# One copy instead of two for the high half of the attention's values

### What is the reference?

```python
def _L0_attn_ref(x, wqkv, wo):
    qkv = jnp.einsum('bsh,hf->bsf', x, wqkv).reshape(b, s, 3, H, D)
    q, k, v = (qkv[:, :, 0], qkv[:, :, 1], qkv[:, :, 2])
    ...
    probs = jax.nn.softmax(logits + causal, axis=-1)
    ctx = jnp.einsum('bhqk,bkhd->bqhd', probs, v).reshape(b, s, H * D)
    return jnp.einsum('bsf,fh->bsh', ctx, wo)
...
h = _L0_tok_ref(x, L0_tok_W)
h = h + _L0_attn_ref(_layernorm(h, axis=-1), L0_attn_wqkv, L0_attn_wo)
h = h + _L0_ffn_ref(_layernorm(h, axis=-1), ...)
```

### What does the change do?

The two copies `value_high(n, 0)` in slot -4 and `value_high(n, 1)` in slot -3 become one instruction over both halves in slot -4. `value_low` moves from slot -2 to slot -3 and waits for one count of `vhi_ready` per unit instead of two.

```diff
-V_AT, VHIGH_AT, VLOW_AT = -5, (-4, -3), -2
+V_AT, VHIGH_AT, VLOW_AT = -5, -4, -3
...
-            def value_high(n, f):
+            def value_high(n):
                 act.wait_ge(v_ready, n + 1)
-                source = pair_ps[PAIR["v", n, 0] % 2][:, f, :].rearrange("p (t h d) -> p t h d", t=4, h=2)
-                nc.scalar.activation(v[:, 0, n % 2, 4 * f:4 * f + 4, :, 0:D], source, ACT.Copy).then_inc(vhi_ready, 1)
+                source = pair_ps[PAIR["v", n, 0] % 2][:, :, :].rearrange("p f (t h d) -> p (f t) h d", t=4, h=2)
+                nc.scalar.activation(v[:, 0, n % 2, :, :, 0:D], source, ACT.Copy).then_inc(vhi_ready, 1)
...
-                for f in range(2):
-                    if unit_at(g, VHIGH_AT[f]) is not None:
-                        value_high(unit_at(g, VHIGH_AT[f]), f)
+                if unit_at(g, VHIGH_AT) is not None:
+                    value_high(unit_at(g, VHIGH_AT))
...
             def value_low(n):
-                dve.wait_ge(vhi_ready, 2 * n + 2)
+                dve.wait_ge(vhi_ready, n + 1)
```

### Where does the old version spend its time?

One profiled execution on the slowest core, in us unless ns is written; L12 is line 12 of the kernel. 1 busy time (PEld: TensorE's weight loads), 2 busy tenths in 40 slices (PEclk: granted clock), 3 DMA queues, 4 the chain that ended last, 5 costly groups with the idle time before them and its releaser, 6 DMA issues. The chain is left out here.

```text
span 1064.8 us, 23861 instructions
## 1 busy us (share of the span) xinstructions
PE 852.9 (80%) x9133; PEld 608.3 (57%) x9133; DVE 665.7 (63%) x1011; ACT 535.7 (50%) x1183; POOL 599.1 (56%) x568
## 2 busy tenths in 40 slices
PE   1367696888888888888888888887419999999995
PEld 1133464556565665665665655664317777777773
DVE  5556585877779679679679679555763333333332
ACT  2115555657566666566566666667512333333331
POOL 6115565668578678678687687667022444333331
PEclk9678796999999999999999999899559999999998
DMA  4324333354434444344444344322696222222221
GB/s 148 99 81 130 112 92 108 98 140 121 128 113 133 114 122 134 113 124 133 111 125 134 101 136 124 104 71 89 242 401 242 41 41 45 46 42 41 41 36 20
DMA packets 82924, 119.08 MB, mean 112 GB/s; under 512 B 7840, under 2 KB 66336, under 8 KB 81664
## 3 DMA queue, kind: packets, MB, share of 16 engines
q1 hardware_dynamic: 74560, 105.22, 31.9%
q0 software_dynamic: 8256, 12.33, 6.4%
HBM read 73.29 MB, written 44.17 MB: 110 GB/s over the span
## 5 line engine op out<-in xcount | busy, mean ns | idle before, releaser
L375 POOL TENSOR_TENSOR probs<-p,probs 128x512 f16<-128x512 f32 (+3 forms) x384 | 387.5, 1026 | 199.6 <-ACT probs L426 193.9
L425 ACT ACTIVATE p<-st 128x512 f32<-128x512 f32 (+3 forms) x384 | 193.0, 503 | 205.7 <-PE st L569 124.4
L707 DVE TENSOR_REDUCE mx<-pair 128x2 f32<-128x1024 f32 (+1 forms) x192 | 181.3, 953 | 94.3 <-PE pair L547 90.5
L426 ACT ACTIVATE probs<-st 128x512 f16<-128x512 f32 (+3 forms) x384 | 194.4, 508 | 0.0
L564 PE MATMUL st<-stack 128*128 128x512 f16 (+3 forms) x384 | 130.8, 341 | 48.0 <-ACT probs L426 47.5
L544 PE MATMUL pair<-stack 128*128 128x512 f16 (+3 forms) x384 | 108.4, 346 | 55.1 <-DVE v L695 19.5
L1113 PE MATMUL bank<-w_experts,x_halves 128*128 x936 | 148.3, 316 | 0.7 <-ACT x_halves L997 0.7
L966 POOL DMA_INDIRECT out<-work,slot_token x39 | 61.6, 1579 | 154.6 <-DVE work L1265 154.6
L584 PEld LDWEIGHTS ctx<-v,probs 128*128 128x128 f16 x3456 | 127.5, 100 | 24.1 <-issue 6.3
L584 PE MATMUL ctx<-v,probs 128*128 128x65 f16 x3456 | 137.4, 197 | 3.9 <-DVE v L695 2.0
L566 PE MATMUL st<-aug 65*128 65x512 f16 (+3 forms) x384 | 130.5, 340 | 0.0
(11 more groups left out here) (148 smaller groups left out, 1296.0 us busy)
## 6 DMA issues: line engine op xcount, KB each, us to landing
part<-wexp SPq DMA_DIRECT2D x64, 272.0 KB, 3.3
w_split<-part SPq DMA_DIRECT2D x64, 272.0 KB, 2.6
w_experts<-w_split SPq DMA_DIRECT2D x8, 2176.0 KB, 19.2
qk_rows<-high SPq DMA_DIRECT2D x32, 256.0 KB, 2.4
qk_rows<-low SPq DMA_DIRECT2D x32, 256.0 KB, 2.5
stack<-qk_rows SPq DMA_DIRECT2D x32, 256.0 KB, 3.6
stack<-qk_rows SPq DMA_DIRECT2D x64, 128.0 KB, 3.5
aug<-qk_rows SPq DMA_DIRECT2D x32, 256.0 KB, 4.4
```

The costliest lines, as they stand in the source:

```text
L375: nc.gpsimd.tensor_tensor(p16[1][:, s // NPC, c:c + w], p32[:, s % RING, 0:w], p16[0][:, s // NPC, c:c + w], ALU.subtract).then_inc(plo_do ...
L425: nc.scalar.activation(p32[:, s % RING, 0:w], st_ps[s % 2][:, 0:w], ACT.Exp)
L426: nc.scalar.activation(p16[0][:, s // NPC, c:c + w], st_ps[s % 2][:, 0:w], ACT.Exp).then_inc(st_free, 1)
L707: nc.vector.reduce_max(mx[:, :, hf].rearrange("p (h q) -> p h q", h=2)[:, :, qt], pair_ps[PAIR["max", n, i] % 2][:, :, 0:w], AX.X).then_in ...
```

### How fast was the old version?

| | |
|---|---|
| time, median of 3 runs | 1071.66 us (1066.69 to 1071.85) |
| the profiled execution: its own time, its span | 1066.57 us, 1064.8 us |
| busy PE, PEld | 852.9 us (80%), 608.3 us (57%) |
| busy DVE, ACT, POOL | 665.7 us (63%), 535.7 us (50%), 599.1 us (56%) |
| mean granted TensorE clock | 0.915 |
| high copies of the values (L417) | 32, median 608 ns |
| low values (L695) | 16, median 1227 ns |

### Did it help?

The edit saved 1.4% of the run time.

The changed kernel takes 1055.25 us (median of 4 runs, 1051.45 to 1057.74), the kernel before 1070.51 us (median of 4, 1066.69 to 1071.85). The ratio is 0.986, with a 95% interval of 0.9818 to 0.9902: a gain of 15.3 us. Of seven executions of the kernel before that were taken beside the last experiment, one took 2172.46 us; the ratios use fast runs alone and leave it out.

The account below looks back on a forecast made before the run. Bound: TensorE, stopping only for short waits, 19.5 us of them for VectorE's low values. 16 units x 0.73 us = 11.7 us, less about a tenth, is 10.5 us: 1071.7 - 10.5 = 1061.2 us, range 1053 to 1068.

Parts of the forecast that it names:

- The chain of waits: Per unit in attention: next scores start 0.45 us later, yet VectorE's low values remain TensorE's last wait before the second maximum piece.
- The gain per unit: Second maximum piece of each unit could start at 431.12 instead of 431.85, 0.73 us gained.
- The number of units: The attention's gain was counted in 16 units of 0.73 us each, 11.7 us at most.
- The sum: 16 units x 0.73 us = 11.7 us at most, about a tenth taken off: 10.5 us gained over the attention.
- The clock: After the pause for the low values, a shorter pause may spare stretches at 1.2 GHz; in the range, not the sum.
- The way to be slower: Wait for exponentials ends last, 0.45 us delay paid in each of 16 units: about 1079 us; slower given 0.04.

Follow-up runs that it names:

- the last experiment: Changed kernel with nine more matmuls of 512 columns per unit ahead of the scores of slot 23, result unread: 1057.25 us, ratio 0.9876.

### Why was the prediction right, and what it left out?

Forecast was 1061 us, 10.5 us less than before, within 1053 to 1068; measured were 1055.25 us, 15.3 us less than the 1070.51 us of the kernel before.

**The main cause.** The second half of the high copy stood behind the next slot's exponentials. With it moved ahead of them, VectorE's low values came sooner and TensorE got the pair bank back sooner. Call hold-up the time from the start of the scores of slot 22 of a unit to the start of the second maximum piece, the first matmul that needs the bank. It fell from 2.82 to 2.00 us in each of 12 units, 10.0 us together. With the shorter pause TensorE's clock also no longer fell to 1.2 GHz just behind it, which it had done in 8 of these 12 units; that is worth about 5 us more. That the place of the copy does it, and not the merging, is shown by two kernels: two copies put back to back in the earlier slot gave the gain of the change within the noise (1054.97 us), and one merged copy in the later slot gave none of it (1069.43 us, hold-up 2.76 us; the kernel before took 1068.73 us beside both). The instruction saved is worth 0.07 us per unit (1.03 us against 1.10 us for the two in a row).

**The chain of waits** was forecast rightly: VectorE's low values were to remain the last wait, and the scores ahead of them to be delayed by 0.45 us. The low values do remain the last (0.15 us), and the scores came 0.42 us later after the start of the copy (1.85 us, before 1.43). The gain per unit was 0.83 us and not 0.73: the copy took 1.03 us and not 1.06, and the low values began 0.03 us after it, not 0.11. The Trainium skill, page "ScalarE: Activation LUTs", section "What ACT_TABLE_LOAD costs", gives for an instruction of this kind with immediate scale and bias 186 ns + 0.833 ns per element of a row, which is 1.04 us here, and about 93 ns of overlap between two in a row; the trace is close, with 1.03 us, and with 1.10 us for two of 0.61 us, an overlap of about 0.12 us.

**The number of units** was too high. The sum took 16 and a tenth off. The pause of 1.41 us is there in 12 units; in two of the early ones TensorE waited 0.21 and 0.22 us for the low values, and the first unit's wait barely changed (2.22 to 2.16 us). All in all the wait for the low values fell from 19.5 to 3.7 us, and the wait for the exponentials rose from 47.5 to 54.5 us. Too many units and too small a gain in each cancelled by luck: 12 x 0.83 = 10 us stands for the 10.5 us forecast.

**The clock** is the step that failed. The prediction saw the lower clock behind this pause and left it to the range as a thing that may help, at nothing in the sum. Behind the pause of 1.41 us TensorE fell to 1.2 GHz (granted 0.50) in 8 of 12 units, behind the present waits of 1.06 and 0.15 us in none. With matmuls added only to fill the old pause, which left the hold-up at 2.82 us, the clock stayed at 2.4 GHz behind it in all 12 units and the kernel took 1063.4 us, 5.3 us less than the 1068.73 us of the kernel before beside it (ratio 0.995, 0.9925 to 0.9976). The same filling in the changed kernel, where the clock doesn't fall, gave nothing measurable (1053.38 us, 0.9863 against 0.986). The Trainium skill, page "TensorE: Matmul & The Clock Gate", section "Part 1: The HAM clock gate (the "warmup" mystery)", says that the array's clock is gated between these two levels by how busy TensorE has been; these kernels agree, with a mean of 0.57 to 0.66 over 4 us in the stretches behind the idle pause where it fell, and 1.00 behind the filled one.

**What each part is worth** can be read from the timelines, from the start of one slot's scores to that of the next. This is the way from slot 22 of the third unit to slot 22 of the fifteenth, in us; it holds the twelve hold-ups and what follows them, in one profiled execution of each kernel:

| | before | before, pause filled | changed | changed, nine matmuls in the hold-up |
|---|---|---|---|---|
| hold-ups | 33.9 | 33.9 | 23.9 | 28.7 |
| from there to the scores of slot 2 | 67.8 | 54.8 | 54.8 | 51.8 |
| slots 3 and 4 | 69.0 | 71.4 | 73.8 | 74.6 |
| slot 19 | 44.0 | 48.9 | 45.6 | 48.9 |
| all other slots | 268.1 | 268.1 | 268.2 | 268.1 |
| together | 482.9 | 477.1 | 466.4 | 472.1 |

The change takes 10.0 us from the hold-ups and 13.0 us from the slots behind them, where the clock had fallen: 1.6 us for each of the eight stretches. It gives 4.8 us back in slots 3 and 4, where TensorE now comes sooner and waits longer, in part for VectorE's maxima ahead of a projection (6.8 us before, 9.0 us now over the whole kernel):

```profile
L518 PE MATMUL pair<-xT,w 128*128 128x512 f16 x384 | 91.6, 390 | 8.9 <-DVE mx L707 6.8
...
L517 PE MATMUL pair<-xT,w 128*128 128x512 f16 x384 | 94.7, 400 | 11.0 <-DVE mx L706 9.0
```

Another 1.6 us are lost in slot 19, where the clock fell in 5 of these units and in 4 before. So the gain is 16.5 us in these units of this execution, and neither part comes through whole. Filling the pause alone leaves 5.8 of the 13.0 us. The 10.7 us between that kernel and the changed one are about the 10.0 us of length, less 2.4 us more waiting in slots 3 and 4, and 3.3 us for two stretches fewer in slot 19, of which it isn't shown that the change is their cause. That 10 us of length and 5.3 us for the clock also add up to the measured 15.3 us is chance: the interval of the gain is 10.5 to 19.5 us. Nor does the kernel with nine matmuls in the hold-up decide how much the length is worth: from the scores of slot 22 to the next unit's first scores it needs 3.66 us, where the changed kernel needs 3.52 and the filled one of before 4.34, so by length only 12 x 0.14 = 1.7 us had to come back, and its 1057.25 us (ratio 0.9822 to 0.993) fit that and no loss at all.

**The way to be slower**, that the wait for the exponentials would end last, did not come about: that wait grew from 0.63 to 1.06 us and still ended before the low values did.

### What carries over to other kernels?

When an engine waits twice in a row for two others, add the two waits and compare the sum: moving work between them takes from one and gives to the other, and only the distance between two fixed matmuls tells the net. Choose the second of the two behind the point where the work that piled up has been caught up with. Where a copy holds a shared bank, put all of it ahead of the work that doesn't need the bank; here it hardly mattered whether it was one instruction or two in a row. And look at the granted clock behind every pause of TensorE that a change shortens: if it falls there in most units, its loss belongs into the sum as a term, less what later waits and stretches elsewhere take back (here more than half).

### What did the runs show of the hardware?

- Matmuls whose result nobody reads made a kernel faster: 5 of 512 columns in a pause of 1.41 us per unit, for 5.3 us in all. The eight stretches at 1.2 GHz that this removed had cost 1.6 us each; three more of them then turned up in slot 19, where each costs 1.6 us too (4.75 us against 3.13 us).
- Nine matmuls of 512 columns in place of 2.04 us of idle time made the way from one fixed matmul to the next 0.43 us shorter than the idle time had (2.39 against 2.82 us). Of this, 0.10 us is that they take 1.94 us and not 2.04. For the rest, the profile's idle time counts from the end of a matmul's record, and a matmul that follows at once starts before that end: two of 128 columns in a row start 0.06 us apart, with 0.22 us recorded for each.
